# Picking 38 columns in pairs, instead of 30 one by one, in a graph network's segment maximum

## What was changed

Picked columns become 19 pairs, 6 columns apart, one pair every 18 columns. The source numbers of a pair lie side by side (256 wide), a distance activation does one node block for both columns, and a "quad" holds two blocks of both columns, so that there are 13 rounds a pair (QUADS) where there were 7 a pick. A pair's two results fill the two halves of one PSUM bank. There are two source buffers for three, loaded one group later relative to the pick. VectorE waits, before it writes a picked column into its slot, for that slot's last write to HBM.

```diff
-PICKED = list(range(37, TILES - 5, 12))
-QUADS = -(-BLOCKS // 4)
+PAIRS = [(37 + 18 * i, 43 + 18 * i) for i in range(19)]
+PICKED = [j for pair in PAIRS for j in pair]
+QUADS = -(-BLOCKS // 2)
...
-        far_src = sb("far_src", [P, 3, P], I32)
+        far_src = sb("far_src", [P, 2, 2 * P], I32)
...
-            return sum(1 for j in picked_in(s) if 4 * (s[2] - 1) * (i - 1) + 3 > j - 12)
+            return sum(1 for j in picked_in(s)[::2] if 4 * (s[2] - 1) * (i - 1) + 3 > j - 12)
...
-                        while far < len(picked_in(s)) and picked_in(s)[far] // 4 - 10 <= g:
-                            if far >= 3:
-                                sp.wait_ge(quad_made, QUADS * (picks_before(n) + far - 2))
-                            sp.dma_start(far_src[:, far % 3, :], picks[far:far + 1, :].to_broadcast([P, P])).then_inc(far_in[far % 3], 16)
+                        while far < len(picked_in(s)) // 2 and PAIRS[far][0] // 4 - 9 <= g:
+                            if far >= 2:
+                                sp.wait_ge(quad_made, QUADS * (picks_before(n) + far - 1))
+                            sp.dma_start(far_src[:, far % 2, :], picks[far:far + 1, :].to_broadcast([P, 2 * P])).then_inc(far_in[far % 2], 16)
...
-                        for b in range(4 * g, min(4 * g + 4, BLOCKS)):
-                            last = nc.scalar.activation(apart[:, z % 2, b % 4, :], far_src[:, c % 3, :], ACT.Abs, bias=node_id[:, b:b + 1], scale=-1.0)
+                        for b in range(2 * g, min(2 * g + 2, BLOCKS)):
+                            last = nc.scalar.activation(apart[:, z % 2, b % 2, :], far_src[:, c % 2, :], ACT.Abs, bias=node_id[:, b:b + 1], scale=-1.0)
...
-                                pe.wait_ge(pooled, m * TILES + PICKED[c - 2] + 1)
+                                pe.wait_ge(pooled, m * TILES + PAIRS[c - 2][1] + 1)
...
-                                for b in range(4 * g, min(4 * g + 4, BLOCKS)):
-                                    last = nc.tensor.matmul(PS[:, (2, 5)[c % 2], 0:D], quads[:, (QUADS * x + g) % 4, b % 4, :], A[:, b, :],
-                                                            start=(b == 0), stop=(b == BLOCKS - 1))
+                                for b in range(2 * g, min(2 * g + 2, BLOCKS)):
+                                    for h in range(2):
+                                        last = nc.tensor.matmul(PS[:, (2, 5)[c % 2], h * D:(h + 1) * D],
+                                                                quads[:, (QUADS * x + g) % 4, b % 2, h * P:(h + 1) * P], A[:, b, :],
+                                                                start=(b + h == 0), stop=(b + h == BLOCKS))
...
-                            dve.wait_ge(picked, picks_before(n) + PICKED.index(j) + 1)
-                            fresh = PS[:, (2, 5)[PICKED.index(j) % 2], 0:D]
+                            c, h = divmod(PICKED.index(j), 2)
+                            dve.wait_ge(written[j // 4 % TEAMS], 16 * (drained(n, j // 4 % TEAMS) + j // 4 // TEAMS))
+                            dve.wait_ge(picked, picks_before(n) + c + 1)
+                            fresh = PS[:, (2, 5)[c % 2], h * D:(h + 1) * D]
```

More of the change, by code:

```diff
@@ L155, in gnn_kernel @@
         hotT = work[:, 0:OHS * P // 2].bitcast(BF16).rearrange("p (k e) -> p k e", e=P)
-        apart = work[:, 1024:2048].rearrange("p (h k e) -> p h k e", h=2, k=4)
+        apart = work[:, 1024:2048].rearrange("p (h k e) -> p h k e", h=2, k=2)
         junk = work[:, 512:768]
@@ L226, in gnn_kernel @@
         first_col = AM[:, 18 * SPAD + 400:18 * SPAD + 402]
-        quads = ring[:].rearrange("p (g k e) -> p g k e", g=4, k=4)
+        quads = ring[:].rearrange("p (g k e) -> p g k e", g=4, k=2)
         load_int = ring[:, 0:4 * TILES].bitcast(I32).rearrange("p (a j) -> p a j", a=4)
@@ L337, in gnn_kernel @@
         fix_made = sem("fix_made")
-        far_in = [sem(f"far_in{k}") for k in range(3)]
+        far_in = [sem(f"far_in{k}") for k in range(2)]
         apart_made = sem("apart_made")
@@ L402, in picks_first @@
         def picks_first(s, i):
-            return sum(1 for j in picked_in(s) if 4 * (s[2] - 1) * (i - 1) + 3 > j - 12)
+            return sum(1 for j in picked_in(s)[::2] if 4 * (s[2] - 1) * (i - 1) + 3 > j - 12)
         def picks_before(n):
-            return sum(len(picked_in(s)) for s in PLAN[:n])
+            return sum(len(picked_in(s)) // 2 for s in PLAN[:n])
         def far_before(n, k):
-            return sum(len(picked_in(s)[k::3]) for s in PLAN[:n])
+            return sum(len(picked_in(s)[2 * k::4]) for s in PLAN[:n])
         def landings(n, k):
@@ L700, in distances @@
                         c, g = x // QUADS, x % QUADS
-                        act.wait_ge(far_in[c % 3], 16 * (far_before(n, c % 3) + c // 3 + 1))
+                        act.wait_ge(far_in[c % 2], 16 * (far_before(n, c % 2) + c // 2 + 1))
                         z = QUADS * picks_before(n) + x
@@ L711, in make_quad @@
                         z = QUADS * picks_before(n) + x
-                        size = min(4, BLOCKS - 4 * (x % QUADS))
+                        size = min(2, BLOCKS - 2 * (x % QUADS))
                         if z >= 4 and (z - 4) % QUADS == QUADS - 1:
@@ L735, in _ @@
                                 nc.scalar.activation(B_cols[:, :, cols(i)], halves(PS[:, 6 + i % 2, 0:D]), ACT.Copy).then_inc(spread2, 1)
-                        make_quads(picks_first(s, BLOCKS), len(picked_in(s)))
+                        make_quads(picks_first(s, BLOCKS), len(picked_in(s)) // 2)
                     def take_ends(b):
@@ L1134, in _ @@
                                       [wide_w[:, c, :] for c in range(K2)]).then_inc(mm_done, 1)
-                        for c in range(picks_first(s, BLOCKS), len(picked_in(s))):
+                        for c in range(picks_first(s, BLOCKS), len(picked_in(s)) // 2):
                             pick_rows(c)
@@ L2073, in picked_rows @@
     import numpy as np
-    return np.ascontiguousarray(rows[2][:, PICKED].T)
+    return np.ascontiguousarray(rows[2][:, PICKED].T).reshape(len(PAIRS), 2 * P)
 def kernel(**inputs):
```

## What the kernel has to compute

```python
def _pool_max(h, edge_src, edge_dst):
    pooled = jax.ops.segment_max(h[edge_src], edge_dst, num_segments=N)
    cnt = jax.ops.segment_sum(jnp.ones((edge_dst.shape[0],), h.dtype), edge_dst, num_segments=N)
    return jnp.where((cnt > 0)[:, None], pooled, jnp.zeros((), h.dtype))

h1 = relu(embeddings @ Wp1.T + bp1)
p1 = _pool_max(h1, edge_src, edge_dst)
x = relu(concatenate([embeddings, p1], axis=1) @ Wm1.T + bm1)
p2 = _pool_max(x, edge_src, edge_dst)          # second max stage
y2 = relu(concatenate([x, p2], axis=1) @ Wm2.T + bm2)
x = _layernorm(y2 + x, ln2_g, ln2_b)
p3 = _pool_max(x, edge_src, edge_dst)          # third max stage
```

## Where the time went without the edit

| what | us |
|---|---|
| time, median of 3 | 6013.59 (6012.48 to 6022.8) |
| profiled execution's own time | 6007.67 |
| its span | 6005.9 |
| PE busy | 3207.4 (53%) |
| GpSimd (POOL) busy | 3215.9 (54%) |
| VectorE (DVE) busy | 2839.2 (47%) |
| ScalarE (ACT) busy | 1733.6 (29%) |

### Its profile

One profiled execution on the slowest core, in us unless ns is written; L12 is line 12 of the kernel. 1 busy time (PEld: TensorE's weight loads), 2 busy tenths in 40 slices (PEclk: granted clock), 3 DMA queues, 4 the chain that ended last, 5 costly groups with the idle time before them and its releaser, 6 DMA issues.

```text
span 6005.9 us, 64715 instructions
## 1 busy us (share of the span) xinstructions
PE 3207.4 (53%) x15422; PEld 2267.3 (38%) x15422; DVE 2839.2 (47%) x8700; ACT 1733.6 (29%) x4725; POOL 3215.9 (54%) x3289
## 2 busy tenths in 40 slices
PE   3130376665776667777677776777790001891100
PEld 2020255554665454455455554444570000440000
DVE  6644233234332356666466674666653332113333
ACT  1000156662665532323323233232340000440000
POOL 5757455544555535666356653566506675007665
PEclk6565688887888879989788897998995555995555
DMA  4546445443554422333223322233216565125555
GB/s 163 178 144 215 147 158 171 154 158 126 161 165 154 145 94 70 89 87 86 73 73 89 87 82 71 77 88 88 79 49 209 185 189 160 63 118 186 173 188 181
DMA packets 280170, 776.97 MB, mean 129 GB/s; under 512 B 64641, under 2 KB 103810, under 8 KB 275842
## 3 DMA queue, kind: packets, MB, share of 16 engines
q0 software_dynamic: 157104, 429.21, 25.5%
q1 hardware_dynamic: 122706, 343.62, 15.0%
HBM read 455.64 MB, written 316.93 MB: 129 GB/s over the span
## 4 chain that ended last, share of the span: by engine, by line
PE 25%; DVE 17%; issue 9%; another core or an unknown queue 7%; ACT 2%; POOL 2%; DVEq 1%; DMA 1%; POOLq 0%; ACTq 0%; SPq 0%
DVE HC L1744 11%; PE PS L1314 10%; PE PS L1306 5%; PE PS L1240 3%; PE PS L1008 2%; DVE HC L1987 2%; POOL HC L508 2%; DVE work L1931 1%; DVE W L1923 1%; PE PS L1295 1%; PE PS L1403 1%; PE PS L1202 1%; PE PS L1002 1%; DVE score L1931 1%
## 5 line engine op out<-in xcount | busy, mean ns | idle before, releaser
L508 POOL DMA_INDIRECT HC<-table,run_max x1113 | 1095.9, 985 | 850.2 <-issue 293.9
L1744 DVE SCALAR_TENSOR_TENSOR HC<-HC,run_rst 128x256 f32<-128x256 f32 x1890 | 915.8, 485 | 1014.2 <-DVE HC L1744 392.9
L484 POOL DMA_INDIRECT HC<-table,idx_src x648 | 633.7, 978 | 704.8 <-PE PS L1314 310.1
L1115 PE MATMUL PS<-AM,ring 128*128 128x256 f32 x3000 | 792.6, 426 | 368.3 <-ACT ring L718 255.8
L1115 PEld LDWEIGHTS PS<-AM,ring 128*128 128x128 f32 x3000 | 626.6, 214 | 533.8 <-ACT ring L718 236.0
L484 POOL DMA_INDIRECT X<-table,idx_src x600 | 594.8, 991 | 309.2 <-issue 137.5
L1306 PE MATMUL PS<-AM,work 128*128 x3744 | 685.4, 297 | 96.8 <-issue 49.2
L1987 DVE SCALAR_TENSOR_TENSOR HC<-HC,fcol,PS 128x257 f32 x1248 | 588.3, 471 | 203.9 <-PE PS L1314 126.4
L508 POOL DMA_INDIRECT HC<-table_typ,run_typ x391 | 379.1, 970 | 459.6 <-DMA table_typ<-HC 295.3
L508 POOL DMA_INDIRECT HC<-table_rel,run_rel x391 | 386.4, 988 | 328.5 <-DMA table_rel<-AM 182.6
L1148 PE MATMUL PS<-ident,HC 128*128 128x128 f32 x10 | 2.9, 386 | 1018.8 <-DVE HC L1744 838.4
(11 more groups left out here) (261 smaller groups left out, 4366.3 us busy)
## 6 DMA issues: line engine op xcount, KB each, us to landing
prefix<-HC SPq DMA_DIRECT2D x485, 512.0 KB
table_typ<-HC SPq DMA_DIRECT2D x18, 1024.0 KB, 3.8
HC<-table,run_max POOLq DMA_INDIRECT x1113
HC<-table,idx_src POOLq DMA_INDIRECT x648
X<-table,idx_src POOLq DMA_INDIRECT x600
HC<-table_rel,run_rel POOLq DMA_INDIRECT x391
HC<-table_typ,run_typ POOLq DMA_INDIRECT x391
table_typ<-AM SPq DMA_DIRECT2D x6, 1024.0 KB, 3.8
```

The costliest lines, as they stand in the source:

```text
L484: pool.indirect_dma_start(held(t)[:, 0:D], None, table, bass.IndirectOffsetOnAxis(ap=idx_src[:, t:t + 1], axis=0)).then_inc(landed[t % AHE ...
L508: pool.indirect_dma_start(run_slot(k), None, src, bass.IndirectOffsetOnAxis(ap=run_idx[s[1]][:, j:j + 1], axis=0)).then_inc(landed[k], 16)
L1115: last = nc.tensor.matmul(PS[:, (2, 5)[c % 2], 0:D], quads[:, (QUADS * x + g) % 4, b % 4, :], A[:, b, :], start=(b == 0), stop=(b == BLOCK ...
L1744: V.scalar_tensor_tensor(run_slot(k), run_slot((j - 1) % SLOTS), run_rst[:, j:j + 1], fresh, fade, join).then_inc(pooled, 1)
```

## Measured

The edit cost 3.0% of the run time.

| | us |
|---|---|
| before, measured beside it | 6014.37 (6009.65 to 6027.28) |
| after | 6199.66 (6190.01 to 6210.86) |
| ratio | 1.0305, 95% interval 1.0293 to 1.0317 |

The range ended at 6080 us and a gain was the forecast. The profiled span of after is 6196.8 us, 190.9 us more than before. Both picked stages grew, from VectorE's first to its last column: the second from 617 to 716 us, the third from 617 to 715 us, 197 us together. The `rel` stage, which has no picks, takes 541 us after and 543 us before.

What follows compares the result with a forecast made beforehand. Picks, with ScalarE and TensorE waiting for each other, were taken to set the pace; 65 to 130 us won from those waits, less some 25 us for complete pairs, gave about 70 us gain: 5940 us, range 5800 to 6080.

Steps and rivals of the forecast that it cites:

- picks set the pace, not gathers: Second max stage: VectorE stood 237 us before picked columns and only 6 us for gathered rows, so picks set the pace.
- the idle third of the picks was TensorE and ScalarE waiting for each other: Picks: TensorE and ScalarE together are busy two thirds of the time; the rest is each waiting for the other.
- half of the waits would be won: Two picked stages, 22 stretches of 18 columns each: half of the 3 to 6 us left is won, 65 to 130 us.
- The 3 to 6 us to halve: Time left per 18 columns: TensorE needs 24 to 27 us where 30 passed before.
- a pair's completeness costs some 25 us: Picked stages: pairs must be complete before their first column is taken, which takes some 25 us off the gain.
- ScalarE saves by pairs: ScalarE's picks: 13 rounds of about 1.6 us a pair, about 3.5 us less per pick, 417 to about 395 us a stage.
- TensorE needs 24 to 27 us for 18 columns: TensorE's row selection in the picked stages: 24 to 27 us of work per 18 columns, where 30 us passed before.
- SyncE's source loads would mostly stop holding back the writes of finished columns: SyncE's queue: source loads come one group later, so their block on prefix writes mostly goes; no size given.
- The way to the slower side: Picked stages: TensorE sets the pace, waits unchanged; 40 us per 18 columns, 32 with half that loss recovered, near 6110 us.

## Review

### Why the prediction was wrong

The prediction had the change 74 us faster; it is 185 us slower. The main cause: once GpSimd has issued indirect gathers back to back for some 7 us, TensorE's completions come late, up to 25 us after the matmul records, until some 3 us after the burst. ScalarE needs them to reuse the buffers of its one-hots (a quad is one such buffer full), so TensorE runs out of quads and VectorE stands before the picked columns. A completed pair lets VectorE finish 18 columns in some 10 us, which frees the slots of 18 columns together. So the gathers come 14, 18 or 25 in a row (between 790 and 1340 us), where all but 4 of the old kernel's 32 bursts were of 15 or fewer. With one wait added that cuts the bursts to at most eight gathers, and all else as in the changed kernel, the time fell from 6199.66 to 5954.3 us. ScalarE's waits for quads whose matmul records had ended fell from 256 to 34 us in the second stage (old kernel: 174).

- **That picks set the pace, not gathers: right about where VectorE waits.** It stood 273.5 us before picked columns in the old kernel's second stage and 317.8 us in the changed one; waits for gathered rows stayed at 18 to 20 us. Its wait for the node rows that TensorE multiplies between picks, 94.8 and then 151.1 us, was not in the prediction. But the gathers, which were to leave the pace alone, set it through the late completions.
- **That the idle third of the picks was TensorE and ScalarE waiting for each other: this step failed.** It read two engines that idle in turn as a handover cost, to be won back by cheaper rounds. ScalarE's wait before full quads in the old kernel was `remote` for 122.3 of 157.2 us, and it was for completions held back beside the work of a third engine, GpSimd, that neither waits for. Such a hold wasn't in the sum at all; with plain copies in place of the gathers it was gone (7.2 us a stage for ScalarE's quads).
- **That half of the waits would be won: the sign failed.** They grew, 157.2 to 255.1 us for ScalarE. The 3 to 6 us to halve were also too many: the 30 us for 18 columns were read from a slice of 100 us, and the whole stage makes it 28.4 us (617 for 391).
- **That a pair's completeness costs some 25 us: mis-sized.** Pairs alone, with the same 30 columns as before, made the kernel 105 us slower (6112.32 beside 6006.79 us), net of what they save, with bursts of 19, 22 and 30 gathers.
- **That ScalarE saves by pairs: right for a pick, wrong for the stage, and worth little.** The round of 1.6 us came out at 1.61, and a pick went from 12.7 to 10.2 us of ScalarE's work. But its busy time in a picked stage went from 370 to 376 us with 38 columns for 30, where the forecast was 417 to 395: it had counted the last round of an old pick, which has one block and takes 1.1 us, as a full one of 1.98 us. Taking another 84 us a stage from it moved the changed kernel by 44 us in all.
- **That TensorE needs 24 to 27 us for 18 columns: right as work, but not what set the time.** A pair took 25.2 us on average (479.2 us for 19) and 23.67 us where it ran unbroken, yet 18 columns took 33 us (716 us for 391). With TensorE's selection streaming half the columns the kernel still took 6107.8 us.
- **That SyncE's source loads would mostly stop holding back the writes of finished columns: wrong.** In the second stage SyncE stood 108.3 us at source loads in the old kernel and 240.1 us in the changed one, and GpSimd's waits for those writes rose from 103.8 to 138.4 us. What this cost by itself is open; the 15 pairs on the old 30 columns had no such wait and lost 105 us all the same.
- **The way to the slower side, TensorE with eight more picks and half of its idle share recovered, near 6110 us: part of the truth.** Its own numbers (27 us of work, 40 us at the old share) give 33 us for 18 columns and some 6160 us, not 32 and 6110; measured were 33 us. But the idle share was not TensorE's own: 38 picks one by one cost 65 us (6072.13 us), and pairing's 105 us went with longer bursts.

Both ends of the range came from the same reading of the idle time. That the changed kernel with short bursts took 5954.3 us, near the 5940 predicted, doesn't save that reading: the waits went because the gathers paused, and not because rounds got cheaper.

Not settled: whether a late completion is a matmul that ran late or a finished one whose signal came late. Once the counter of used quads moved again after a burst, it stepped for four finished quads in 0.27 us, where their matmuls need 1.73 us each, which speaks for the second. Nor was it tried whether the length of a burst matters by itself or the number of gathers in flight, which the added wait also limits, whether plain copies issued on GpSimd would do the same, and what the added wait does to the old kernel. The Trainium skill (DMA: Bandwidth & Descriptors, SWDGE vs HWDGE vs iDMA) says that a GpSimd core computes the descriptors of its DMAs and puts them into rings in SBUF, while those issued by SyncE or ScalarE are made in hardware; the two kinds differed here as 255.1 to 7.2 us of wait, but no run shows that the rings are the reason.

### What to carry to other kernels

Where the profile gives a long wait to `remote`, or to an engine whose record had ended long before, lay the timelines of all engines side by side, with those that the waiting one doesn't depend on, before the idle time is booked as a gain to be had. When GpSimd gathers beside TensorE work whose results others wait for, look at how many gathers come in a row: what frees many buffers at once makes long bursts, and a pause at every eighth column took 4% off this kernel (6199.66 to 5954.3 us). Coarser handovers are paid in what they release at once, also on engines that the change never touches.

### What the runs showed of the hardware

- Gathers issued by GpSimd 1.25 us apart went with late completions of TensorE. In the old kernel, the changed one, the 15 pairs and the 38 single picks ScalarE's wait was 5 to 11 us for a burst of 14 or 15 gathers, 12 to 14 for 18, 19 to 21 for 22 and 35 for 30; bursts of eight or fewer left none, unless another had ended less than 2.5 us before. With the added wait, where all bursts were of 6 to 8, 2.5 to 5.2 us apart, each left 0 to 3.2 us.
- The same bytes in plain copies issued by SyncE did not, at 210 GB/s, a DMA share of 0.63 and 66,668 packets in the stage, against 139 GB/s, 0.42 and 33,348.
- A wait added to an engine that was idle half the time already (GpSimd, 334.90 us busy of 716) made the kernel 245 us faster.
- TensorE's mean granted clock in the second stage was 0.84 in the old and in the changed kernel, 0.89 with the short bursts and 0.97 with plain copies. After 971.4 us, idle behind a late completion, TensorE got 0.50 (1.2 GHz) for 975 to 981 us, where it had had 1.00 (2.4 GHz) for 960 to 970 us, and its next 8 records took 3.78 us where 8 took 1.73 us before, so a long burst costs some of the pace of the work behind it as well.
